# Reordering the last projections, splitting weight decoding differently and rebuilding the second norm in a one-layer transformer kernel

## What was changed

Five things change together.

- The order of the last projections is keys 6, third quarter of the queries, keys 7, values 6, values 7. The quarter's copy and rotation move with it.
- Group 0's keys and queries are read before anything else; group 1's are issued once those of group 0 have landed, and the three code units that followed group 0's reads now follow group 1's.
- Seven tiles are stashed instead of nine, so ScalarE passes two tiles during the projections instead of four. One tile and one pass of the next stand before the second norm instead of one tile and three passes; no pass stands between the norm and the feed-forward steps; fourteen tiles are decoded within the steps instead of eleven. The feeding order begins with the tile decoded at the norm and two stashed ones.
- The second norm takes the variance broadcast over all partitions from a matmul with a full 128x128 matrix, and the square root and its inverse are worked out on 128x256 tiles, without the transposing matmuls.
- The adapters' matmuls use zero-padded operands: 96 columns of weights instead of 32 or 16, and 128 rows instead of 32 or 16. The zeros are set by GpSimd. In the first step the adapter's first product and the gate's matmuls run alternately over k, and the copy of z is waited for after gate and up.

```diff
@@ -105,21 +105,24 @@
...
 G, U, DN = range(3)
-STASHED = 9
-DIRECT = NF - STASHED
+STASHED = 7
+KEPT_AHEAD = 2
+DIRECT = NF - STASHED - 1
 UNITS = 3 * NF
 STASH_UNITS = 3 * STASHED
-UNITS_IN_BLOCK = (0, 0, 3, 0, 3, 0, 3, 0)
+UNITS_IN_BLOCK = (0, 0, 0, 0, 3, 0, 0, 0)
+LINES_OF_BLOCK = {1: (0, 0), 2: (0, 1), 5: (1, 0), 6: (1, 1)}
 UNITS_IN_GROUP = (2,) * NKV
-PASSES_BEFORE_X1 = 3
+PASSES_BEFORE_X1 = 1
 SCALED_TOGETHER = 4
...
 
-    order, kept, made = [], list(range(STASHED)), list(range(STASHED, NF))
-    for i in range(NF):
-        order.append(made.pop(0) if (i * DIRECT) % NF < DIRECT else kept.pop(0))
+    order, kept, made = [STASHED, *range(KEPT_AHEAD)], list(range(KEPT_AHEAD, STASHED)), list(range(STASHED + 1, NF))
+    left = NF - len(order)
+    for i in range(left):
+        order.append(made.pop(0) if (i * DIRECT) % left < DIRECT else kept.pop(0))
     return order
...
@@ -190,14 +193,16 @@
...
 LORA_ROWS = 2 * R
-
-
-KQ_USES = [("k", 0), ("k", 1), ("k", 2), ("q", 0), ("k", 3), ("q", 1)] + [("k", b) for b in range(4, NBLK)] + [("q", 2), ("q", 3)]
+FULL = 3 * P // 4
+
+
+KQ_USES = [("k", 0), ("k", 1), ("k", 2), ("q", 0), ("k", 3), ("q", 1)] + [("k", b) for b in range(4, NBLK - 1)] + [("q", 2), ("k", NBLK - 1), ("q", 3)]
 USE_OF = {use: n for n, use in enumerate(KQ_USES)}
...
 TAKEN_EARLY = 2
-Q_OF_BLOCK = {2: 0, 3: 1}
-LATE_Q = (2, 3)
+VALUES_LATE = NBLK - 2
+Q_OF_BLOCK = {2: 0, 3: 1, VALUES_LATE: 2}
+LATE_Q = 3
 LATE_Q_AT = 5
...
@@ -318,11 +324,10 @@
...
             relu = [sb(f"relu{b}", [P, OWN], on=st) for b in range(2)]
-            z = sb("z", [LORA_ROWS, OWN], on=st)
-            dz = z[0:R, :]
-            lora_b = [sb(f"lora_b{b}", [LORA_ROWS, 2, P], on=st) for b in range(RING)]
-
-            dlora_b = sb("dlora_b", [R, D], on=st)
+            z = sb("z", [P, OWN], on=st)
+            lora_b = [sb(f"lora_b{b}", [P, 2, P], on=st) for b in range(RING)]
+
+            dlora_b = sb("dlora_b", [P, D], on=st)
             used = 2 * RING * D + 2 * KD * OWN + 6 * OWN + RING * 2 * P + D
...
@@ -386,11 +391,19 @@
...
         step_of = {f: i for i, f in enumerate(FEED)}
-        in_lines = [(3 * f + u, 1 if f == NF - 1 else 3, i) for f in range(STASHED + 2, NF) for i in range(LINES) for u in range(3 if f == NF - 1 else 1)]
-        lines_of_step = [-(-i * len(in_lines) // (NF - 3)) for i in range(NF - 2)] + [len(in_lines)] * 3
-        tiles_of_step = [[f for f in range(STASHED + 2, NF) if lines_of_step[i] <= max(at for at, (n, _, _) in enumerate(in_lines) if n // 3 == f) < lines_of_step[i + 1]]
-                         for i in range(NF)]
-        units_after_step = (3 * (STASHED + 2) + 3 * np.cumsum([len(t) for t in tiles_of_step])).tolist()
+        in_lines = [(3 * f + u, 1 if f == NF - 1 else 3, i) for f in range(STASHED + 1, NF) for i in range(LINES) for u in range(3 if f == NF - 1 else 1)]
+        in_lines = in_lines[PASSES_BEFORE_X1:]
+        decoded_at, lines_of_step = {STASHED - 1: -1, STASHED: -1}, [0]
+        for i in range(NF):
+            at, share = lines_of_step[-1], -(-(i + 1) * len(in_lines) // (NF - 2))
+            while at < min(share, len(in_lines)) and decoded_at[in_lines[at][0] // 3 - 2] < i:
+                at += 1
+                f = in_lines[at - 1][0] // 3
+                if at == len(in_lines) or in_lines[at][0] // 3 != f:
+                    decoded_at[f] = max(i, step_of[f] - RING)
+            lines_of_step.append(at)
+        tiles_of_step = [[f for f in range(STASHED + 1, NF) if decoded_at[f] == i] for i in range(NF)]
+        units_after_step = (3 * (STASHED + 1) + 3 * np.cumsum([len(t) for t in tiles_of_step])).tolist()
         assert units_of_block[-1] % 3 == 0 and units_of_group[-1] + 2 == STASH_UNITS and units_after_step[-1] == UNITS
...
@@ -504,18 +517,19 @@
...
                 load_keys(0)
+                sp.wait_ge(v_done, NBLK)
+                sp.wait_ge(kq_in[0], 9 * DMA)
+                load_keys(1)
                 for n in range(sent, units_of_block[-1] + UNIT_BUFS):
...
                     sent = n + 1
-                sp.wait_ge(v_done, NBLK)
-                load_keys(1)
                 for n in range(last_key, len(KQ_USES)):
...
                         sp.wait_ge(s_used, NMAX + 1)
-                    if g + 2 == LATE_Q[0] * 2:
+                    if g + 2 == LATE_Q * 2:
                         for b in range(2):
...
@@ -534,7 +548,7 @@
...
                         sp.wait_ge(up_done, i - RING + 1)
-                    sp.dma_start(lora_b[i % RING][:, :, 0:width(f)], lora_b_d[:, :, f * P:f * P + width(f)]).then_inc(lora_b_in[i % RING], DMA)
+                    sp.dma_start(lora_b[i % RING][0:LORA_ROWS, :, 0:width(f)], lora_b_d[:, :, f * P:f * P + width(f)]).then_inc(lora_b_in[i % RING], DMA)
                     if not is_stashed(f):
...
@@ -554,10 +568,11 @@
...
                 sp.wait_ge(o_done, KD // 2)
-                sp.dma_start(dlora_b[:], dlora_b_d).then_inc(dlora_in, DMA)
+                sp.wait_ge(zeroed, 2)
+                sp.dma_start(dlora_b[0:R, :], dlora_b_d).then_inc(dlora_in, DMA)
                 for i in range(RING - 1):
                     load_step(i)
-                for n in range(sent, 3 * (STASHED + 2) + UNIT_BUFS):
+                for n in range(sent, 3 * (STASHED + 1) + UNIT_BUFS):
                     load_unit(n)
...
@@ -604,9 +619,12 @@
...
                 load_mods(range(2 * KD, 2 * KD + MOD_RING))
-                pool.dma_start(lora_a[:], lora_a_d).then_inc(lora_in, DMA)
-                pool.dma_start(dlora_a[:, 0:NF - 1, :], dlora_a_d).then_inc(lora_in, DMA)
-                pool.dma_start(dlora_a[0:TAIL, NF - 1, :], dlora_at_d).then_inc(lora_in, DMA)
+                pool.memset(lora_a[:, KD * LORA_ROWS:], 0.0)
+                pool.memset(dlora_a[:, (NF - 1) * R:], 0.0).then_inc(zeroed, 1)
+                pool.dma_start(lora_a[:, 0:KD * LORA_ROWS], lora_a_d.rearrange("p k r -> p (k r)")).then_inc(lora_in, DMA)
+                pool.dma_start(dlora_a[:, 0:(NF - 1) * R], dlora_a_d.rearrange("p f r -> p (f r)")).then_inc(lora_in, DMA)
+                pool.wait_ge(zeroed, 1)
+                pool.dma_start(dlora_a[0:TAIL, (NF - 1) * R:NF * R], dlora_at_d).then_inc(lora_in, DMA)
                 for k in range(WQ_RING, KD):
...
@@ -617,6 +635,11 @@
...
                     pool.dma_start(wo[:, k - WO_RING, :], wo_d[:, k, :]).then_inc(late_wo_in[k - WO_RING], DMA)
+                pool.wait_ge(o_done, KD // 2)
+                for b in range(RING):
+                    pool.memset(lora_b[b][:], 0.0)
+                pool.memset(z[:], 0.0)
+                pool.memset(dlora_b[:], 0.0).then_inc(zeroed, 1)
                 load_mods(range(MODS_BEFORE_X1, len(MOD_TILES)))
...
@@ -693,13 +716,15 @@
...
                 root(1)
-                tile_lines(0, range(LINES // 2))
                 for b in range(1, NBLK):
...
                         root(b + 1)
-                    tile_lines(b // 2, range(b % 2 * LINES // 2, (b % 2 + 1) * LINES // 2))
-                    copy_v(b)
+                    if b in LINES_OF_BLOCK:
+                        f, part = LINES_OF_BLOCK[b]
+                        tile_lines(f, range(part * LINES // 2, (part + 1) * LINES // 2))
+                    for late in (() if b == VALUES_LATE else (VALUES_LATE, b) if b == VALUES_LATE + 1 else (b,)):
+                        copy_v(late)
                     if b == BIAS_AFTER:
...
@@ -707,8 +732,7 @@
...
                         copy_q(Q_OF_BLOCK[b])
-                for q in LATE_Q:
-                    copy_q(q)
+                copy_q(LATE_Q)
 
...
@@ -733,19 +757,20 @@
...
                 copy_o(NKV - 1)
+                act.activation(work[:, 3, :], vmask[:, 0, 0:2], ACT.Sqrt)
                 tile_lines(STASHED, range(LINES))
                 tile_lines(STASHED + 1, range(PASSES_BEFORE_X1))
-                act.activation(work[:, 3, :], vmask[:, 0, 0:2], ACT.Sqrt)
                 for j in range(KD):
...
                     act.activation(squares[:, j, :], h2[:, j, :], ACT.Square).then_inc(squared, 1)
-                root(NBLK)
+                act.wait_ge(var_done, 1)
+                act.activation(relu[0][:], var_ps, ACT.Sqrt, bias=eps[:]).then_inc(root2_done, 1)
                 for j in range(KD):
...
                     act.activation(h2[:, j, :], h2[:, j, :], ACT.Identity, scale=mod_c[:, CB, j:j + 1], bias=mod_c[:, SB, j:j + 1]).then_inc(h2_ready, 1)
-                tile_lines(STASHED + 1, range(PASSES_BEFORE_X1, LINES))
                 act.wait_ge(z_done, 1)
-                act.activation(z[:], z_ps, ACT.Copy, scale=1 / SIGNED).then_inc(z_copied, 1)
+                act.wait_ge(zeroed, 2)
+                act.activation(z[0:LORA_ROWS, :], z_ps[0:LORA_ROWS, :], ACT.Copy, scale=1 / SIGNED).then_inc(z_copied, 1)
                 for i, f in enumerate(FEED):
...
@@ -757,7 +782,7 @@
...
                 act.wait_ge(z_done, 2)
-                act.activation(dz, dz_ps, ACT.Copy, scale=1 / SIGNED).then_inc(z_copied, 1)
```

(86 more changed lines are left out.)

## The program it belongs to

```python
mod = (_silu(L0_c) @ L0_wmod).reshape(L0_c.shape[0], 6, 1, -1)
sa, ca, ga, sb, cb, gb = (mod[:, 0], mod[:, 1], mod[:, 2], mod[:, 3], mod[:, 4], mod[:, 5])
ga = (2 * (ga >= 0) - 1) * jnp.maximum(jnp.abs(ga), 0.25)
gb = (2 * (gb >= 0) - 1) * jnp.maximum(jnp.abs(gb), 0.25)
h = _layernorm(x, axis=-1) * (1 + ca) + sa
x = x + ga * _L0_attn_ref(h, L0_attn_Wq, L0_attn_Wk, L0_attn_Wv, L0_attn_Wo)
h = _layernorm(x, axis=-1) * (1 + cb) + sb
x = x + gb * _L0_ffn_ref(h, ...)
...
# attention: x is (1, 2048, 1024); rotary embedding on q and k; causal softmax; @ Wo
...
# feed-forward: Wg, Wu, Wd = NF4[codes] * absmax
y1 = x1 @ Wg + x1 @ g_lora_a @ g_lora_b
y2 = x1 @ Wu + x1 @ u_lora_a @ u_lora_b
x3 = jax.nn.relu(y1) * y2
y3 = x3 @ Wd + x3 @ d_lora_a @ d_lora_b
```

## Where the time went without the edit

| measure | value |
|---|---|
| time, median of 3 runs | 819.27 us (818.73 to 819.62) |
| the profiled execution | 820.83 us, span of its slowest core (core 4) 819.0 us |
| spans of the eight cores | 795.5 to 819.0 us |
| TensorE busy | 754.0 us (92%) |
| VectorE busy | 508.8 us (62%) |
| ScalarE busy | 496.5 us (61%) |
| stash<-decs_sb stores | 27 of 512 KB |

### Profiler output for the unedited kernel

One profiled execution on the slowest core, in us unless ns is written; L12 is line 12 of the kernel. 1 busy time (PEld: TensorE's weight loads), 2 busy tenths in 40 slices (PEclk: granted clock), 3 DMA queues, 4 the chain that ended last, 5 costly groups with the idle time before them and its releaser, 6 DMA issues.

```text
span 819.0 us, 8243 instructions; the slowest of 8 cores (795.5 to 819.0 us)
## 1 busy us (share of the span) xinstructions
PE 754.0 (92%) x2980; PEld 540.7 (66%) x2980; DVE 508.8 (62%) x794; ACT 496.5 (61%) x448; POOL 33.7 (4%) x81
## 2 busy tenths in 40 slices
PE   1899999899566999999999998889999999999998
PEld 1476877688445565556555476667777777777765
DVE  5474858787237699999999966244464745551302
ACT  1016645456301877887788976689999998683100
POOL 0112000000100000000000010000000000000000
PEclk9988887788857999999999999589999999999999
DMA  8996996985692696788563558335446346432001
GB/s 257 290 292 207 297 287 202 268 286 152 164 268 72 158 245 172 204 220 231 192 193 125 183 176 253 115 118 164 164 152 237 109 143 212 162 97 80 0 1 51
DMA packets 59465, 147.42 MB, mean 180 GB/s; under 512 B 6712, under 2 KB 30328, under 8 KB 56456
## 3 DMA queue, kind: packets, MB, share of 16 engines
q1 hardware_dynamic: 51712, 119.04, 48.4%
q0 software_dynamic: 7712, 27.86, 11.5%
HBM read 123.54 MB, written 23.33 MB: 179 GB/s over the span
## 4 chain that ended last, share of the span: by engine, by line
PE 69%; DVE 6%; DMA 6%; ACT 3%; SPq 1%; issue 1%; DVEq 0%; ACTq 0%
PE ps L1342 19%; PE ps L1259 14%; PE ps L1359 10%; PE ps L1209 4%; PE ps L1128 3%; PE ps L1348 3%; PE ps L1236 3%; DMA xt_sb<-xt_d 2%; PE ps L1239 2%; PE ps L1151 2%; PE ps L1203 2%; ACT decs_sb L641 2%; DMA qs_sb<-qh_scratch 2%; DMA cods_sb<-dcodes_d 2%; PE ps L1355 1%; PE ps L1164 1%
## 5 line engine op out<-in xcount | busy, mean ns | idle before, releaser
L641 ACT ACTIVATE decs_sb<-decs_sb,cuts_sb 128x3072 f32<-128x3072 f32 (+2 forms) x170 | 326.3, 1926 | 2.8
L1342 PE MATMUL ps<-h_sb,gu_ring_sb 128*128 128x256 f32 (+1 forms) x704 | 164.4, 387 | 0.0
L1342 PEld LDWEIGHTS ps<-h_sb,gu_ring_sb 128*128 128x128 f32 (+1 forms) x704 | 131.8, 190 | 28.2 <-issue 8.4
L729 ACT ACTIVATE pt_sb<-ps 128x512 f32<-128x512 f32 x136 | 80.1, 600 | 38.4 <-PE ps L1236 26.8
L641 ACT ACTIVATE decs_sb<-cods_sb,cuts_sb 128x3072 f32<-128x3072 int32 (+3 forms) x34 | 65.1, 1921 | 46.0 <-DMA cods_sb<-dcodes_d 42.8
L1359 PE MATMUL ps<-x_sb,d_ring_sb 128*128 128x256 f32 (+1 forms) x352 | 81.9, 385 | 0.0
L1259 PE MATMUL ps<-pt_sb,v_all_sb 128*65 128x512 f32 (+1 forms) x160 | 81.5, 593 | 0.2 <-ACT o_sb_sb L718 0.2
L1128 PE MATMUL ps<-xt_sb,wkc_sb 128*128 128x256 f32 x256 | 72.7, 451 | 7.2 <-DMA xt_sb<-xt_d 4.3
L1359 PEld LDWEIGHTS ps<-x_sb,d_ring_sb 128*128 128x128 f32 (+1 forms) x352 | 65.0, 190 | 17.3 <-issue 9.3
L778 DVE SCALAR_TENSOR_TENSOR decs_sb<-cods_sb,decs_sb 128x1024 f32<-128x1024 f32 (+3 forms) x36 | 74.7, 2079 | 2.1 <-DVE cods_sb L775 0.5
L1084 DVE SCALAR_TENSOR_TENSOR x_sb<-relu_sb,ps 128x256 f32<-128x256 f32 (+1 forms) x22 | 9.1, 419 | 102.4 <-ACT relu_sb L756 102.4
(11 more groups left out here) (154 smaller groups left out, 845.1 us busy)
## 6 DMA issues: line engine op xcount, KB each, us to landing
wm_sb<-wmod_d POOLq DMA_DIRECT2D x40, 512.0 KB, 12.8
stash<-decs_sb SPq DMA_DIRECT2D x27, 512.0 KB, 7.1
cods_sb<-gcodes_d SPq DMA_DIRECT2D x21, 512.0 KB, 7.9
cods_sb<-ucodes_d SPq DMA_DIRECT2D x21, 512.0 KB, 6.8
cods_sb<-dcodes_d SPq DMA_DIRECT2D x21, 512.0 KB, 9.2
gu_ring_sb<-stash SPq DMA_DIRECT2D x18, 512.0 KB, 7.6
xt_sb<-xt_d SPq DMA_DIRECT2D x8, 1024.0 KB, 18.0
xtok_sb<-x_d SPq DMA_DIRECT2D x8, 1024.0 KB, 10.9
```

The costliest lines, as they stand in the source:

```text
L641: ins = act.activation(decs[0:rows, b:b + count, 0:cols], source[0:rows, b:b + count, 0:cols], ACT.Prelu, scale=scale, bias=cuts[0:rows, i ...
L729: act.activation(pt[at % PT_RING][:], st_ps[at % ST_BANKS], ACT.Exp, scale=SCALE).then_inc(p_ready, 1)
L1342: last = pe.matmul(out, w[:, k * n:(k + 1) * n], h2[:, k, :], start=(k == 0), stop=False)
```

## On the chip

The edit saved 2.6% of the run time.

The changed kernel takes 797.13 us (median of 4 runs, 796.38 to 798.24) where the kernel before takes 819.44 us (4 runs, 818.73 to 821.03): a ratio of 0.9738, with a 95% interval of 0.9716 to 0.9761. That is 22.3 us less; the forecast was 801 us.

A forecast was written before the change was run, and what follows sets the result against it. TensorE was taken to set the end nearly everywhere except two holes: 13 us won at group 0 and 17 around the norm, together 30, less 12 given back in the feed-forward steps; predicted 801 us, range 788 to 816.

The forecast's parts named there:

- The hole at group 0: End of the projections, TensorE waiting for group 0's keys and queries: 13 us won by shorter transfer and earlier rotation.
- The third quarter's rotation: Before the attention loop: it leaves the path to TensorE's 5.0 us wait, 4 us off.
- The 7 us of the transfer: Last transfer of group 0, 14.11 us beside 3 MB of units and stores: runs nearly alone, 7 us off.
- the order leaves keys 7 where they were: Last projections: reordering doesn't bring keys 7 forward, two of the last five products ahead and two behind, as before.
- The second norm: Around the norm: 17 us won from fewer passes, a shorter variance and an earlier copy of z.
- The variance matmuls: At the second norm: the variance, 7.00 us, needs half the matmuls, 2.5 us off.
- The two passes that went: Around the second norm: two of three ScalarE passes go, 2 x 2.86 us won.
- The three passes behind the norm: Behind the norm, 8.6 us: no longer hold the copy of z, nor that copy step 0's gate and up; 9 us off.
- The steps: Feed-forward: 17 more ScalarE passes, 49 us against 43.5 us idle; 12 us lost, net of faster adapter matmuls.
- the 15 or 16 behind the net 12: Feed-forward steps: the loss to ScalarE's passes before subtracting a few us for adapter matmuls; the prediction states only the net 12.
- a few us: Feed-forward steps: gain from faster adapter matmuls, already netted in the 12 us loss.

## Afterwards

### Why the forecast of 801 us came close, though some of its terms were wrong

The forecast (801 us, range 788 to 816) was a sum of three: 13 us won where group 0's keys are awaited, 17 us around the second norm, 12 us given back in the feed-forward steps because ScalarE's decode passes are too many there. The kernel took 797.13 us against 819.44. Where a stretch is given without a core, it is taken from one time for each of the eight cores, and these are medians. The terms, one by one:

**The hole at group 0: forecast 13 us, measured 11 to 12 us, right in size, wrong in one cause.** From the last product of keys 7 to the first score product a core took a median of 32.1 us before and 23.4 after, and from there to the attention loop 27.7 and 24.6 (differences of the medians). That is 11.8 us; taken as a difference of medians throughout, from keys 7 to the attention loop, it is 10.9. In the traces the steps of the first distance are, as medians: keys 7 waiting for VectorE 3.1 and 1.5 us, rotation 5.9 and 5.9, stores and issues 9.2 and 9.1, the rest, which is the last transfer, 13.6 and 6.8. The third quarter's rotation was worth 3.5 us, shown by putting the old order of products back alone. The 7 us of the transfer the forecast had put down to the three units and their stores that were issued right behind group 0's reads. That is wrong: with these loads put back alone the transfer took 6.96 us on core 4 and the kernel 796.07 us, no slower than the changed one. Nor was it, on most cores, the two query weight loads that go out at the same moment: with the old order of products, and so with them there again, the transfer took 6.60 us on core 7. The two put back together, as they were before, were not tried, so what made it 13.6 us stays open. Over the kernels the transfer ran from 5.6 to 14.7 us and tended to agree within the pairs of cores 0 and 1, 2 and 3, 4 and 5, 6 and 7 (counted from the end of the last issue: before, 7.7 and 7.7 on cores 2 and 3, 13.5 to 14.7 on the others; with the old order of products 13.3 and 13.3 on cores 0 and 1, 5.6 to 6.3 on the others), so traffic of the neighbouring core is a candidate, which wasn't tried. Not every pair agrees: with nine tiles stashed and the decode behind keys 7 it was 6.2 and 10.6 us on cores 0 and 1 and 6.2 and 9.1 on cores 2 and 3. And in the kernels with seven tiles stashed the longer transfers are on just those cores whose granted clock in the projections was 0.96 and more. The Trainium skill, in "HBM Reference", section "Specifications (TRN2)", says that the two cores of a pair share the bandwidth of their memory; most of these pairs fit that, but no run here isolates it.

**The projections: not in the forecast, 6.7 us.** The last product of keys 7 came at 189.4 us instead of 196.1 (medians). The forecast said that the order leaves keys 7 where they were, and missed that two tiles fewer are decoded there. Before, the loads of x for blocks 5 and 7 stood on the queue behind three code units and three stores, the one for block 7 took 15.60 us on core 0, and TensorE waited for both. TensorE's waits, core 0 of the kernel before, 60:190 (engine line waited for, us in total, times, longest):

```profile
PE ps L1128 <- DMA xt_sb<-xt_d: 12.8, 2, 6.7
```

In the changed kernel's trace six cores have no gap at all between 60 and 190 us. With nine tiles stashed again keys 7 went back to 195.6 us. The 6.7 us mix two levels of the granted clock: on the cores at 0.79 to 0.81 keys 7 went from 198.3 us (four cores) to 189.4 (six), on those at 0.90 and more from 194.7 (four) to 169.6 (two).

**The second norm: forecast 17 us, measured 9.8, and 4.2 of those are the adapters'.** From the last attention product to the first down product the medians went from 80.9 to 71.1 us (core by core 75.8 to 85.5 before, 71.0 to 71.2 after). With the adapters' matmuls unpadded again and all else as changed it is 75.3 us, so the norm's own changes are worth about 5.5 us of the forecast 17. They weren't undone one at a time; what follows is read from traces. The variance matmuls gave 3.3 us (7.00 to 3.73), a little more than the 2.5 forecast. The two passes that went were counted with their full 5.7 us; but they ran while TensorE was still at the output projection and the mean, and TensorE's own wait at the variance shows what they cost (timeline, core 4 of the kernel before; in brackets the idle time before it and what ended it):

```profile
510.91 1.28 ACT L738 ACT_TABLE_LOAD   x1
512.76 6.99 PE L1306 MATMUL ps<-inv_d_sb,v_var_sb 128*128 128x1 f32 x32 [3.82 <-ACT v_var_sb L741]
```

3.82 us, of which 0.96 are left after; and the table load of 1.28 us, which the change moves ahead of the passes, was part of it. The three passes behind the norm were counted with 9 us. They held the copy of z until 535.47, but TensorE ran z's product and the gate's meanwhile and sat idle for only 2.50 us (core 4) before the adapter's product that needs the copy. After the change the copy waits for TensorE, which runs z's product and the gate's by turns: on core 5 the last piece of h2 was ready near 499.1 us, z was copied at 504.50. The distance from the last piece of h2 to the copy is 8.5 us on core 4 before and 5.4 us on core 5 after. The inverse root on whole tiles costs 1.4 us more than the small one did (from the end of the variance to the first piece of h2: 3.2 us before on core 4, 4.6 after on core 5), mostly one reciprocal of 1.75 us.

**The steps: forecast 12 us lost, measured 8.4 us lost, the net of two terms that hide each other.** Against a padded step ScalarE's passes cost 25.4 us, not the 15 or 16 behind the net 12: with the passes run on half of the columns the distance from first to last down product is 232.9 us on every core, in the changed kernel it is 258.3 (median). The mechanism was as forecast: more passes per step than fit in TensorE's time, TensorE ahead for some steps and then waiting for x3, the columns that the down product reads (18.6 us on core 5, 15.1 to 19.9 over the cores), and behind the longer of these waits it runs part of the next group slower, 5.3 us instead of 3.6 for 16 matmuls (core 5 of the changed kernel; the granted clock was 0.62 from 601 to 607 us, for a part of it the lower level of 1.2 GHz, and 1.00 from 607.3 to 619):

```profile
601.18 1.17 PE L1367 MATMUL ps<-x_sb,dlora_a_sb 128*96 128x256 f32 x2 [5.15 <-DVE x_sb L1111]
602.14 5.31 PE L1371 MATMUL ps<-x_sb,d_ring_sb 128*128 128x256 f32 x16
```

Against it stands the padding of the adapters' operands, which the forecast had put at "a few us": a step in which TensorE doesn't wait takes 11.65 us instead of 12.54, and where ScalarE doesn't hold the steps it is 233.0 us from first to last down product (nine tiles stashed again) instead of 249.9, that is 17 us. Counted in the other order both terms are smaller: with the adapters unpadded the stretch takes 260.0 us, so against an unpadded step, which is what the forecast reckoned with, the passes cost 10.1 us and not 15 or 16, and the padding then gives back 1.7. The padding's gain lies only in part in the adapter's own matmuls: of the 0.89 us 0.38 and 0.10 are the two pairs with 32 rows and the pair with 16 columns, and the rest is in the groups of 16 behind them, 3.55 to 3.65 us to the next start instead of 3.45. The Trainium skill says in "TensorE: Matmul & The Clock Gate", section "LDWEIGHTS (loading the stationary operand)", that a 32x128 weight load takes as long as a 128x128 one. The load itself does here (182 and 190 ns); its surroundings don't: before, TensorE's weight loads idled 14.0 and 6.7 us at the adapter's lines and 8.5 and 7.4 us at the matmuls behind them, and hardly at all after:

```profile
PEld ps L1348 <- issue: 14.0, 42, 0.4
PEld ps L1359 <- issue: 8.5, 20, 0.4
PEld ps L1342 <- issue: 7.4, 22, 0.4
PEld ps L1355 <- issue: 6.7, 20, 0.4
```

(waits of the kernel before, core 4, 544:800; on core 5 of the changed kernel the rows of this kind are 2.4, 0.7 and 0.3 us.)

**The main cause.** The median core won 17.6 us before the attention loop and 9.8 us from attention to the first down product, and lost 8.4 us in the steps. The first gain goes with the smaller stash: with nine tiles stashed again and all else as changed, the attention loop begins at 254.9 us, where it began before (254.4), instead of 236.8. Of the second, 4.2 us are the padding and about 5.5 the norm. The loss is ScalarE's passes: with half of their columns the steps take 232.9 us instead of 258.3.

Yet moving two tiles of the decode out of the projections into the steps, which looks like the core of the change, lost time on balance: it brings the attention loop 18.1 us forward (254.9 to 236.8) and costs 25.3 us in the steps (233.0 to 258.3). The kernel with nine tiles stashed again took 791.96 us, ratio 0.9671 (0.9637 to 0.9704), 5 us less than the changed kernel; there the gain is 17 us of shorter steps and 9.8 us before them. The parts don't add up one by one: once ScalarE holds the steps, the padding is nearly hidden, and undoing it alone cost 5 to 6 us (802.93 us) and not 17. And part of what the smaller stash gained was a matter of place, not of amount: with nine tiles stashed and only the decode ahead of keys 7 moved behind their rotation, the first score product came 24.4 us after keys 7 instead of 35.7 (23.4 in the changed kernel), and the kernel took 783.66 us, ratio 0.9558 (0.9512 to 0.9604).

So the sum came out near the time by luck, because errors met. Against the 19.0 us of the median core, in differences of medians, the forecast lacked 6.7 us in the projections and lost 3.6 us too many in the steps, and it had 2.1 too many at the hole and 7.2 too many at the norm. What is left between the median core (19.0 us) and the time (22.3 us) is that the slowest core lay closer to the median after the change: spans of 795.5 to 819.0 us before, with a median of 809, and of 769.2 to 795.4 after, with a median of 789.

### What to carry to other kernels

When work moves from one stage to another, compare the helper engine's work per step with the main engine's time per step in the stage that receives it: here 4.75 passes of 2.85 us and a ReLU, 13.9 us, against 11.65 us, and the main engine's slack is used up after some steps. With nine tiles stashed it was 4.15 passes, 12.2 us by the same reckoning, and the steps stayed TensorE's (233.0 us). Ask what stands in the queue ahead of the one item that everybody waits for: a single decode ahead of the last keys cost more (8.3 us of the kernel's time) than the order of the loads that seemed to be the bottleneck. A small matmul of odd shape in a stream of full ones is to be costed by the distance to the next start, its neighbours included, not by its own duration.

### What the runs showed of the hardware

- **In the projections the granted clock was near 0.8 on some pairs of cores and 0.9 to 1.0 on the others.** Between 60 and 190 us, core 0 and core 7 of the changed kernel, and core 0 of the kernel before (window, length, busy us of PE, PEld, DVE, ACT and POOL with counts, granted clock, DMA share, GB/s):

```profile
60.00:190.00 130.00, 130.00 (x492) 106.85 (x492) 89.55 (x212) 48.63 (x51) 8.14 (x17) 0.81 0.77 234
```

```profile
60.00:190.00 130.00, 120.26 (x549) 101.59 (x547) 95.62 (x227) 50.62 (x56) 9.61 (x20) 1.00 0.80 250
```

```profile
60.00:190.00 130.00, 108.25 (x459) 89.86 (x458) 94.98 (x212) 72.92 (x58) 6.88 (x13) 0.92 0.89 269
```

  Core 0 has no gap and runs 492 matmuls at 0.81; core 7 has 10 us of gaps and runs 549 at 1.00, and ends keys 7 at 171.5 us, 17 us ahead. In each profiled run the two cores of a pair were at the same level or close to it, and which pairs ran fast changed from run to run. Core 0 lost 22 us of gaps with the change, went from 0.92 to 0.81 and brought keys 7 forward by only 6.7 us. Whether the missing gaps lower the clock isn't shown: cores 2 to 5 of the kernel before stood at 0.79 to 0.81 with 3 to 6 us of gaps, its others at 0.90 to 0.93 with 19 to 24 us, and a slower TensorE has fewer gaps of itself. In the feed-forward steps of the kernel with halved passes all eight cores ran without a gap at 1.00. The Trainium skill, in "TensorE: Matmul & The Clock Gate", Part 1, tells of a current limiter that takes a whole die to 13/16, which is 0.81; the level agrees, but here cores 4 and 5 of a die stood at it and cores 6 and 7 did not.
- A reciprocal on VectorE took 1.75 us for 128x256 values, where a product of two tiles of that shape took 0.42 us (core 5 of the changed kernel, at 491.16 and 492.95 us).
- Padding the contraction from 32 to 128 rows, and 16 columns of weights to 96, made a pair of matmuls (128x256 output, f32) shorter (0.62 to 0.43 us and 0.53 to 0.43 us from start to start), not longer.
